# A decoder layer on one core: norms and routing in other slots of the attention steps, the last group walked through two weight sets at the end

**Profile.** One profiled execution on the slowest core, in us unless ns is written; L12 is line 12 of the kernel. 1 busy time (PEld: TensorE's weight loads), 2 busy tenths in 40 slices (PEclk: granted clock), 3 DMA queues, 4 the chain that ended last, 5 costly groups with the idle time before them and its releaser, 6 DMA issues.

```text
span 1050.6 us, 16762 instructions
## 1 busy us (share of the span) xinstructions
PE 986.3 (94%) x6248; PEld 877.2 (83%) x6248; DVE 620.9 (59%) x1718; ACT 424.6 (40%) x1076; POOL 175.3 (17%) x140
## 2 busy tenths in 40 slices
PE   4879999999999999999988799999999999999996
PEld 3769889999989999998876587888888888888875
DVE  7578675556555556555644645465555555555566
ACT  3584554433433333535454354342342233233223
POOL 4031113211132112312111300030020021012000
PEclk9799999999999999999999899999999999999999
DMA  7010001100013000000000030113124123213112
GB/s 260 21 51 12 1 2 43 40 1 2 1 53 106 1 2 1 2 1 2 1 1 2 1 117 22 42 62 115 61 64 141 60 60 136 67 61 136 62 49 91
DMA packets 25069, 51.19 MB, mean 49 GB/s; under 512 B 4195, under 2 KB 6629, under 8 KB 24229
## 3 DMA queue, kind: packets, MB, share of 16 engines
q1 hardware_dynamic: 24996, 50.24, 14.5%
HBM read 48.00 MB, written 2.23 MB: 48 GB/s over the span
## 4 chain that ended last, share of the span: by engine, by line
PE 81%; DVE 10%; ACT 7%; issue 2%; DMA 0%; SPq 0%; DVEq 0%; ACTq 0%
PE bank L339 67%; PE bank L400 5%; PE bank L523 4%; PE bank L407 2%; ACT prob L718 1%; ACT xn L659 1%; ACT L653 1%; DVE raw L1264 1%; DVE stats L1020 1%; DVE hh_lo L1268 1%; DVE raw L1256 1%; ACT hh_hi L853 1%; PE bank L370 1%; ACT x L659 1%; PE bank L351 1%
## 5 line engine op out<-in xcount | busy, mean ns | idle before, releaser
L718 ACT ACTIVATE prob<-prob,nbias 128x128 f32<-128x128 f32 x256 | 99.7, 391 | 191.4 <-DVE nbias L1122 191.4
L339 PE MATMUL bank<-hT_hi,wm_hi 128*128 128x512 f32 x400 | 159.8, 400 | 2.9 <-ACT raw L839 2.9
L339 PE MATMUL bank<-hT_hi,wm_lo 128*128 128x512 f32 x400 | 159.2, 398 | 0.0
L339 PE MATMUL bank<-hT_lo,wm_hi 128*128 128x512 f32 x400 | 158.4, 396 | 0.0
L853 ACT ACTIVATE hh_hi<-raw 128x512 fp32r<-128x512 f32 x88 | 55.6, 631 | 209.4 <-DVE raw L1264 209.4
L919 POOL TENSOR_TENSOR prob<-prob,rinv 128x512 f32<-128x512 f32 x64 | 66.6, 1040 | 408.0 <-DVE rinv L1133 408.0
L1256 DVE TENSOR_TENSOR raw<-bank,raw 128x512 f32<-128x512 f32 x100 | 69.0, 690 | 95.1 <-PE bank L339 83.3
L339 PE MATMUL bank<-hT_hi,w_qk_hi 128*128 128x512 f32 x256 | 114.3, 447 | 3.8 <-issue 3.5
L339 PE MATMUL bank<-wm_hi,hh_hi 128*128 128x256 f32 x400 | 113.6, 284 | 3.3 <-DVE hh_lo L1268 3.3
L339 PE MATMUL bank<-wm_hi,hh_lo 128*128 128x256 f32 x400 | 113.1, 283 | 0.0
L339 PE MATMUL bank<-wm_lo,hh_hi 128*128 128x256 f32 x400 | 113.0, 282 | 0.0
(11 more groups left out here) (146 smaller groups left out, 2212.6 us busy)
## 6 DMA issues: line engine op xcount, KB each, us to landing
raw_m<-in_w_moe SPq DMA_DIRECT2D x6, 1920.0 KB, 8.3
weight<-cw_rows SPq DMA_DIRECT2D x80, 128.0 KB, 2.9
raw<-in_w_att SPq DMA_DIRECT2D x32, 256.0 KB, 3.1
weight<-cw_rows SPq DMA_DIRECT2D x16, 224.0 KB, 2.9
weight<-cw_rows SPq DMA_DIRECT2D x16, 192.0 KB, 2.8
weight<-cw_rows SPq DMA_DIRECT2D x16, 160.0 KB, 2.6
x<-in_xT SPq DMA_DIRECT2D x4, 512.0 KB, 5.8
ctx_sb<-in_ctxT SPq DMA_DIRECT2D x4, 512.0 KB, 9.0
```

The costliest lines, as they stand in the source:

```text
L339: mm = nc.tensor.matmul(out_ap, stat(a), mov(b), start=first and n == 0, stop=last and n == total - 1, **kw)
L718: ins = nc.scalar.activation(prob[:, b, :], prob[:, b, :], ACT.Exp, bias=nbias[:, b:b + 1], scale=SCALE, accum_out=rowsum[:, b:b + 1])
```

**Starting point.**

| | before |
|---|---|
| median of three runs | 1050.92 us |
| the profiled execution's own time | 1052.36 us |
| span of the profiled execution | 1050.6 us |
| TensorE matmuls (PE) busy | 986.3 us, 94% |
| VectorE (DVE) busy | 620.9 us, 59% |
| ScalarE (ACT) busy | 424.6 us, 40% |
| GpSimd (POOL) busy | 175.3 us, 17% |
| TensorE's granted clock, mean | 0.98 |
| chain that ended last | PE 81%, DVE 10%, ACT 7%, issue 2% |

**Task.**

```python
x = layernorm(x + (x @ (Wr + Wc) + bias))       # decay matrices, 256 x 256
x = layernorm(x + q * scan(d * r + ctx * ctx))  # q = x, a running sum along the sequence
h = rmsnorm(x, ln1_w)
x2 = x + softmax(causal(q @ k.T / sqrt(128))) @ v @ wo      # q, k, v = h @ wq, wk, wv
t = rmsnorm(x2, ln2_w)
cw = top6(softmax(t @ gate_w.T)), normalised
routed = sum over e of cw[e] * ((silu(t @ eg[e].T) * (t @ eu[e].T)) @ ed[e].T)
shared = (silu(t @ sg.T) * (t @ su.T)) @ sd.T
x = layernorm(x + x2 + routed + shared)
```

**Change tried.**

- The decay product of groups 1 to 3 is a plain f32 product of the unsplit operands; group 0's is split as before. The bias of both halves comes in one matmul over two rows. Group 0's low part and the bias parts are made on VectorE, not on GpSimd. Groups 1 to 3 have their raw sums copied out of PSUM by ScalarE.
- Group 3's decay product lies in steps 0 and 1 of attention; that of group 2 stays ahead of it.
- 34 matmuls on zeros run on TensorE before the first product.
- The walk is quad 0 and quad 1 through groups 0 to 3, quads 2 and 3 through groups 0 to 2, then quads 2 and 3 through group 3. There are six weight sets in place of four: those of quads 2 and 3 are loaded and split twice.
- All 64 steps are written out on every engine.
- The pieces of the first norms and of the routing stand at other places of the steps, and VectorE adds the output projection (`add_outputs`) in the step after. Groups 0, 1 and 2 are routed from steps 51, 55 and 59 on; only group 3 is routed in the expert stage. The combined weights of groups 0 and 1 are stored during attention, from a buffer of their own. The first body's expert weights are split in steps 30 to 38, not in the last quad.

The diff, cut to its core:

```diff
-STEPS = G * HQ
-VISITS = STEPS // 2
+WALK = ([(0, g) for g in range(4)] + [(1, g) for g in range(4)] + [(2, g) for g in range(3)] + [(3, g) for g in range(3)]
+        + [(2, 3), (3, 3)])
+SETS = [b for b in range(len(WALK)) if b == 0 or WALK[b][0] != WALK[b - 1][0]]
+LAST = HQ * len(WALK)
+ENDS = [max(b for b in range(len(WALK)) if WALK[b][1] == g) for g in range(4)]
+WARM = 34
...
+        def refill(n, back):
+
+            return (n - back) % HQ == 0 and (n - back) // HQ in SETS[1:]
+
+        def after(g):
+
+            return HQ * ENDS[g] + HQ + 2
...
TensorE
+            def attend_decay(g, half, ps):
...
+                for t in range(TG * g + 2 * half, TG * g + 2 * half + 2):
+                    if g == 0:
+                        mm = split_matmul(ps[:, cols(t % 2, D)],
...
+                    else:
+                        for c in range(KD):
+                            mm = nc.tensor.matmul(ps[:, cols(t % 2, D)], x_in[:, c, cols(t)], wsum[:, c, :], start=False,
+                                                  stop=c == KD - 1, skip_group_check=True)
+                mm.then_inc(xw_done, 1)
...
+            pe.wait_ge(warm_ready, 1)
+            for _ in range(WARM):
+                nc.tensor.matmul(bank[7][:], hT[0][:, 0, 0:P], hT[0][:, 0, 0:N], start=True, stop=True)
...
+            def routing(n, at):
+
+                for g in range(G - 1):
+                    r = n - after(g)
+                    if (r, at) == (3, "middle"):
+                        turn_stream(g, 0, (cwT_ready, g) if g else None)
+                    if (r, at) == (3, "late"):
+                        turn_stream(g, 1, (h_lo, KD * (G + g) + 1))
+                    if (r, at) == (4, "late"):
+                        logits(g)
+                    if (r, at) == (5, "middle"):
+                        turn_logits(g)
+                    if (r, at) == (7, "start"):
+                        turn_weights(g)
...
-            for j in range(STEPS):
-                attention_step(0, j, True)
-            with pe.Fori(1, QUADS - 1) as i:
-                for j in range(STEPS):
-                    attention_step(i, j, False)
...
+            for n in range(LAST):
+                attention_step(n)
...
ScalarE
+                k = 16 * (set_of(n) + 1)
+                if refill(n, -3):
+                    weights_high(ld_qk[0], k + 16, *qk_parts(0))
+                    weights_high(ld_v[0], k + 16, *v_parts(0))
+                if refill(n, -2):
+                    weights_high(ld_qk[1], k + 16, *qk_parts(1))
+                if refill(n, -1):
+                    weights_high(ld_qk[2], k + 16, *qk_parts(2))
+                    weights_high(ld_v[1], k + 16, *v_parts(1))
+                if refill(n, 0):
+                    weights_high(ld_qk[3], k, *qk_parts(3))
+                    weights_high(ld_o[0], k, *o_parts(0))
+                if refill(n, 2):
+                    weights_high(ld_o[1], k, *o_parts(1))
...
+                if at == "end" and n % 2 == 0 and 30 <= n < 30 + 2 * JB:
+                    expert_weights_high(0, (n - 30) // 2)
...
+                    if (r, at) == (1, "middle"):
                         sum_squares(g)
+                    if (r, at) == (2, "middle"):
                         stream_root(g)
+                    if (r, at) == (2, "end"):
                         stream_norm(g)
...
VectorE
-            def attention_step(i, j, first):
...
+            def attention_step(n):
+                if n >= 2:
+                    copy_probs(n - 2)
+                first_norms(n, "start")
+                routing(n, "start")
+                if n >= 1:
                     row_bias(n - 1)
+                first_norms(n, "masked")
+                if n % 2 == 0 and n >= 4:
+                    add_outputs((n - 4) // 2)
+                if n >= 2:
+                    split_outputs(n - 2)
+                if n >= 1:
                     inverse_sum(n - 1)
+                first_norms(n, "before")
                 dve.wait_ge(k_done, n + 1)
                 nc.vector.tensor_copy(kT[:], K_PS[:]).then_inc(k_sbuf, 1)
...
+                first_norms(n, "end")
+                routing(n, "end")
...
             copy_probs(LAST - 2)
             row_bias(LAST - 1)
-            split_outputs(LAST - 2, STEPS - 2)
+            add_outputs(LAST // 2 - 2)
+            split_outputs(LAST - 2)
             inverse_sum(LAST - 1)
-            stream_scale(2)
-            route(1)
             copy_probs(LAST - 1)
-            split_outputs(LAST - 1, STEPS - 1)
-            add_outputs(QUADS - 1, STEPS + 1)
+            split_outputs(LAST - 1)
+            add_outputs(LAST // 2 - 1)
+            probabilities(2)
+            route(2)
```

More of the change, by code:

```diff
@@ L40, with decoder_layer @@
 PRODUCTS = ((0, 0), (0, 1), (1, 0))
-def decoder_layer(nc, xT, ctxT, bands, ident_in, mask_in, aw, bias, decay, columns, w_att, gateT, w_moe, cw_dram, out):
+def decoder_layer(nc, xT, ctxT, bands, picks, ident_in, mask_in, aw, bias, decay, columns, w_att, gateT, w_moe, cw_dram, out):
     with ExitStack() as ctx:
@@ L275, in _ @@
             load_o(0, 1)
-            load_group(ctx_sb, ctxT, ld_ctx, 2)
             load_group(ctx_sb, ctxT, ld_ctx, 3)
             sp.dma_start(gate_raw[:], gateT).then_inc(ld_gate, 16)
[L279 to L283, removed]
-                for h in (1, 2):
[L285 to L290, removed]
-                for p in range(2):
[L292 to L295, removed]
+            for i in range(1, len(SETS)):
+                quad = WALK[SETS[i]][0]
+                sp.wait_ge(qk_ready[0], i)
+                load_qk(quad, 0)
+                sp.wait_ge(v_ready[0], i)
+                load_v(quad, 0)
+                for h in (1, 2):
+                    sp.wait_ge(qk_ready[h], i)
+                    load_qk(quad, h)
+                sp.wait_ge(v_ready[1], i)
+                load_v(quad, 1)
+                sp.wait_ge(qk_ready[3], i)
+                load_qk(quad, 3)
+                for p in range(2):
+                    sp.wait_ge(o_ready[p], i)
+                    load_o(quad, p)
+                if i == 1:
+                    sp.wait_ge(run_T, 2 * G)
+                    sp.dma_start(raw_m[:], w_moe[0]).then_inc(ld_moe, 16)
+            for g in range(2):
+                sp.wait_ge(cwT_ready, g + 1)
+                sp.dma_start(cw_dram[:, group_of(g)], cwT[:]).then_inc(cw_stored, 16)
             def load_weights(i, s):
@@ L380, in _ @@
                 turn_sums(0, half, PREP_PS[0][half])
-            attend_decay(2)
-            attend_decay(3)
+            attend_decay(1, 1, PREP_PS[1][1])
+            for half in range(2):
+                attend_decay(2, half, PREP_PS[2][half])
             pe.wait_ge(xn_ready, TG)
@@ L472, in turn_weights, with first_norms @@
                 mm.then_inc(cw_T, 1)
[L474 to L487, removed]
+            def first_norms(n, at):
+                for g in range(1, G):
+                    r = n - HQ * (g - 1)
+                    if (r, at) == (0, "middle"):
+                        if g == 1:
+                            attend_decay(G - 1, 0, O_PS)
+                        turn_sums(g, 0, R_PS)
+                    if (r, at) == (0, "end"):
+                        pe.wait_ge(x_scanned, 2 * g + 1)
+                        turn_sums(g, 1, R_PS)
+                    if (r, at) == ((2, "end") if g == 1 else (3, "middle")):
+                        pe.wait_ge(xn_ready, TG * (g + 1))
+                        pe.wait_ge(x_scanned, 2 * g + 2)
+                        turn_normed(g, 0, R_PS)
+                    if (r, at) == ((3, "middle") if g == 1 else (3, "late")):
+                        pe.wait_ge(h_lo, KD * g + 1)
+                        turn_normed(g, 1, R_PS)
+                if (n, at) == (1, "middle"):
+                    attend_decay(G - 1, 1, O_PS)
@@ L507, in attention_step @@
[L507 removed]
+                project(n, 0, Q_PS, [0])
+                routing(n, "start")
+                if n == 2:
+                    pe.wait_ge(x_raw, 6)
+                if n >= 2:
+                    weighted_values(n - 2)
+                if h == 0 and n < HQ * G:
+                    pe.wait_ge(h_lo, KD * (g + 1))
+                project(n, 0, Q_PS, [1]).then_inc(q_done, 1)
+                if n >= 1:
                     pe.wait_ge(k_sbuf, n)
[L509 removed]
@@ L510, in attention_step @@
-                if last:
-                    route_middle(j)
+                project(n, 1, K_PS).then_inc(k_done, 1)
+                first_norms(n, "middle")
+                routing(n, "middle")
                 if h % 2 == 0:
[L513 to L518, removed]
+                    values(n)
+                elif n >= 3:
+                    project_out(n)
@@ L519, in attention_step @@
+                first_norms(n, "late")
+                routing(n, "late")
+                if n == 0:
+                    pe.wait_ge(x_raw, 4)
+                if n >= 1:
```

(163 more changed lines are left out.)

425 lines of the change are left out of this document (197 added, 228 removed).

**Forecast.** TensorE, busy 94% of the span, was taken to set the kernel's end, with gains at the two ends of attention. Terms of 4 + 2 + 4 + 12 = 22 us gave 1029 us, range 1015 to 1043.

**Outcome.** Change in run time: -4.0%.

The changed kernel takes 1009.43 us (median of four runs, 1006.56 to 1012.86); before it is 1052.74 us in the same comparison (four runs). The ratio is 0.9597, with a 95% interval of 0.954 to 0.9655. The time lies under the forecast range: the gain is 43 us here, and 40 us where both kernels ran again on another chip; 22 were counted.

A forecast was written before the change was run, and what follows sets the result against it.

The forecast's parts named there:

- The end of attention: From 520 to 600 us: about 20 us lost to idle time and low clock, 12 us of it counted as gain.
- the filler: End of attention: group 3 walked last, with groups 0 to 2 finished earlier, to win 12 us.
- the third group's routing in attention: Adds about 3 us of TensorE work in attention but leaves the expert stage, so counted as even.
- The start: Start of attention: net gain of 3 to 4 us, plus 2 us from the norms.
- an earlier first projection: Start: first projection brought forward by about 7 us, an estimate.
- group 3's product inside attention: Start: group 3's eight f32 products of 256 columns, now inside attention, cost about 3.6 us.
- the norms: First quad: better places for the norms may save 2 us more.
- Three reasons: Start: warm-up matmuls, shorter VectorE and GpSimd work ahead of group 0, later groups off its chain; about 7 us together.
- The bound that was read for the first projection: Start: the first projection cannot run before hT_lo is made at about 47.2 us.
- Loops: Loop edges: one cost 2.1 us of issue; two or three go, for 4 us.
- The way to the other side: Last eleven steps: exponentials wait behind weight splits and routing; 3 us each, 33 us, near 1062 us; slower chance 0.04.

**Why the prediction was wrong: both ends were worth more than counted.**

Step n is counted here from VectorE's copy of k in it to that in the next step; the first k copy is that of step 0.

**The main cause.** Work was put into a better order on queues that each engine takes in order; there is hardly less of it (TensorE busy 986.3 us before, 980.9 after). With three parts of that order put back at once (the pieces of the routing in the slots that they had before, the walk that takes every set of weights through all four groups, and the later groups' norms ahead of group 0's at the start) the kernel took 1035.07 us, against 1010.42 us for the changed kernel and 1050.73 us for the one before on the same chip: 24.7 of the 40.3 us. Put back alone, the old routing slots cost 10.9 us in steps 52 to 63, the old order at the start some 10 us of the median (1020.21 against 1009.43 and 1010.42), and the old walk a net 4.8 us in the trace. The other 15.7 us (not the 15.7 us of steps 52 to 63 below) are traced only in part.

**The end of attention: half the size, and the gain put down to the wrong part.** The prediction took the idle time and low clock from 520 to 600 us, 20 us, and counted on 12 of it from groups 0 to 2 being done earlier and group 3 walked last as filler. The trace gained 15.7 us in steps 52 to 63 and 7.6 us behind them. Three steps of it failed. First, the stretch read was too short: the losses began in step 54, at 485 us, and reached past 600 us (from 600 to 620 us TensorE was busy 16.72 of 20 us at a granted clock of 0.91). Second, the filler is not what took the stalls out of the steps. With the pieces of the routing back in their old slots and the new walk kept, steps 52 to 63 took 108.57 us against 97.68; with the old walk and the new slots, 91.10 us. The slots had no term in the sum, and they are worth 10.9 us. Third, the third group's routing in attention was called even. The new walk, which brings it there, made the steps 6.6 us longer and what lies behind them 11.4 us shorter in that comparison; with slots, walk and start put back together, the part behind step 63 takes 467.4 us, as before, against 459.8. So a term put at nothing brought 4.8 us net.

The mechanism stands in one stretch of the timeline of the kernel before, in step 58 (VectorE, ScalarE, TensorE):

```profile
524.88 0.69 DVE L1163 COPY kT<-bank 128x512 f32<-128x512 f32 x1 [1.36 <-PE bank L339]
532.62 0.17 DVE L1102 TENSOR_SCALAR var<-mv 128x4 f32<-128x4 f32 x1 [7.06 <-ACT xn L708]
532.70 0.68 DVE L1111 COPY pT<-bank 128x512 f32<-128x512 f32 x1
...
530.41 0.59 ACT L780 ACTIVATE logitT<-bank 16x512 f32<-16x512 f32 x1 [1.38 <-PE bank L339]
530.90 0.40 ACT L708 ACTIVATE xn<-xs 128x256 f32<-128x256 f32 x1
...
533.44 1.77 PE L400 MATMUL bank<-pT,v_sb 128*128 128x128 f32 x8 [2.36 <-DVE pT L1111]
534.87 0.77 PE L339 MATMUL bank<-hT_hi,w_qk_hi 128*128 128x512 f32 x1
535.44 0.63 PE L339 MATMUL bank<-hT_lo,w_qk_hi 128*128 128x512 f32 x1
```

VectorE stands 7.06 us in front of group 1's variance. It waits for ScalarE's squares, which stand on ScalarE's queue behind a copy of group 0's logits, which waits for TensorE. The copy of the probabilities, needed by TensorE, is next on VectorE's queue and has no part in any of this. Then TensorE idles 2.36 us, and its next products come at the slower pace (0.63 us against 0.40). The changed kernel takes the squares a step later and the variance a step after that, behind the copy. VectorE waited 19.0 us for ScalarE's squares before, not at all after, and 18.2 us with the old slots put back.

**The start: three times what was counted.** Forecast were 7 us from an earlier first projection, less 3.6 us for group 3's product inside attention, and 2 us from the norms: 6 us. The trace gained 12.1 us up to the first k copy and 2.2 us in steps 0 to 12. The step that failed is the size of the earlier projection, which no row stood for. Three reasons were given. Two brought little that shows, the warm-up and the shorter work ahead of group 0's product: that product began at 13.10 us, against 13.56, and without the warm-up the kernel took 1012.18 us, not to be told from 1009.43. The third, the later groups taken off group 0's chain, is the one that counted, and it was worth more than all three were given. The bound that was read for the first projection, the end of `hT_lo` at 47.2 us, was a little late as well: it began at 46.64 us. What counted stands in the chain of waits of the kernel before, behind that product:

```profile
24.86 3.35 issue
...
34.93 2.87 PE bank L339 x12
37.83 0.77 DVE stats L1020 x2
40.43 2.07 ACT xn L659 x4
43.24 1.93 ACT xs L659 x4
45.17 0.59 ACT hT_hi L665
45.78 1.41 DVE hT_lo L1077 x2
```

VectorE takes group 2's statistics (37.83) before it scales group 0, and they wait for group 2's product on TensorE, which runs at a granted clock of 0.50 after the gap at 24.86. Then ScalarE applies group 2's first norm (43.24) before group 0's high part. With group 1's and 2's work put ahead of group 0's again in the changed kernel, the first k copy came at 49.95 us, and at 46.79 to 47.31 us in three more kernels with this order; it came at 49.91 us before, and at 35.62 to 43.39 us in four executions with the new order. The 2.2 us in steps 0 to 12 are near the 2 us forecast for the norms, but no run put the norms back, and two kernels with the same code in these steps differ by 1.1 us there.

**Group 3's product costs what it should, and is paid.** An unsplit product is not shorter on TensorE: half a group took 1.92 us of f32 products in the changed kernel at full clock, and 1.63 us of split ones before. Group 3's lies in steps 0 and 1 and takes twice 1.92 us, near the 3.6 us forecast. The Trainium skill says under FP8 and Floating Point Precision, TensorE Precision Notes, that a true FP32 product makes four passes through the array. The trace agrees in kind: four such products in 1.92 us are 0.48 us each, and one of the twelve split ones, of as many columns, is 0.14 us (1.63 / 12).

**Loops.** 4 us were counted for two or three edges; steps 12 to 52 gained 2.9 us. The trace of the kernel before shows one edge there, of 2.1 us of issue, and no other idle time of TensorE from 156 to 470 us.

**The way to the other side did not open.** The prediction's strongest case against a gain had two more weight sets hold the exponentials back by 3 us a step, 33 us in eleven. The eleven steps from 52 to 63 take 7.87 to 9.96 us each, and TensorE waits 1.2 us in all for VectorE's copies of the probabilities there. The walk, with its two more weight sets and group 2's routing, made these steps 6.6 us longer, 0.6 us each.

**What stays open.** Of the 15.7 us that the three parts leave, the output additions put at the start of the next step are some 4 (1039.41 against 1035.07 us), and the loop edge 2 to 3 by the trace of the kernel before. Putting the early splits of the expert weights back changed no time (1035.09 against 1035.07), but TensorE was idle for 2.3 us more in steps 52 to 63. With the 1.1 us of the additions that comes to the idle time before (12.2 us, against 8.7 with the three parts undone). The rest in these steps is a lower clock, 0.92 before against 0.98 to 1.00 in these runs. The same 2.36 us of idle time was followed by 0.87 in one step and by 1.00 in another, so how much of this clock the new order gives back, and how much is chance of the one profiled execution, is not shown.

**What to carry to other kernels.**

Where several chains share in-order queues, look for an instruction of a side chain that waits for another engine in front of one that the limiting engine needs: here 19.0 us of VectorE's waiting stood before the copies of the probabilities. Place such a consumer a step behind its producer, and behind the urgent piece of its own step. When counting what a stall costs, allow for the slower clock that can follow it (1.6 us a step here, in some steps and not in others), and read the losses from the first step that is longer than its neighbours to the first that is normal again, not from a round stretch.

**What the runs showed of the hardware that was not expected.**

- The start scatters from execution to execution with the same code. In the four profiled executions whose start is that of the changed kernel, the first k copy came at 35.62, 37.79, 39.34 and 43.39 us. Up to 1.65 us of that lie ahead of TensorE's first product, in a load that took 3.91 to 5.56 us. In the slowest, TensorE idled 2.08 us at 21 us and then had a granted clock of 0.54 in 23 to 37 us; in the fastest it idled the same 2.08 us at 20 us and was granted 1.00 throughout; in the second, the clock was 0.53 in 14 to 25 us, behind the 2.2 us gap that follows the warm-up. So the same gap is followed by the lower level (1.2 GHz) in one execution and not in another.
- The same holds within one execution: with the three parts undone TensorE was idle for 2.36 us in step 58 and in step 62, and its granted clock was 1.00 in the one (11.51 us) and 0.87 in the other (13.08 us).
- The granted clock of the records can stand at 1.00 while TensorE runs at half pace. With the warm-up matmuls left out it read 1.00 from the start, yet each run of twelve split products took 2.86 us, where the changed kernel, executed again, took 1.62 us; 2.86 us is also what twelve of them took in the kernel before at a recorded 0.50, from 30.93 us. The chain of waits, first without the warm-up, then of the changed kernel again:

```profile
14.91 2.86 PE bank L369 x12
...
18.49 2.86 PE bank L369 x12
```

```profile
13.86 1.62 PE bank L369 x12
15.48 0.42 PE bank L385
15.90 1.63 PE bank L369 x12
```

The Trainium skill warns under TensorE: Matmul & The Clock Gate, Seeing it yourself, that the clock events in a trace have been seen to be unreliable; this trace agrees, by 2.86 us against 1.62 at the same recorded clock.
